# Entmax threshold search by paired bn_stats, with relus on ScalarE and GpSimd

## What was changed

The score rows of two heads (a duo) are read by one bn_stats of 512 values, the inner index stepping from one head to the other (1 KB apart), so that the even and odd statistics of the instruction are those of the two heads. There are four evaluations in place of five; the last two update tau by a longer formula that uses the evaluation before as well. The relus of evaluations 1 to 3 go to ScalarE (duos 0 and 1) and GpSimd (duos 2 and 3, as min and max with tau); VectorE keeps the bn_stats and the updates, which now cover both tiles of the pair in one chain of small operations. The final relu is done by ScalarE for 12 of the 16 heads of a pair, and by VectorE for 4. TensorE's slot order changes, with the transposes of the two tiles apart, and in the woven-in chunks the gate products wait for silu alone and the up products for the hidden product.

```diff
-NEWTON = 5
-ACT_HEADS = 4
-DVE_HEADS = MH - ACT_HEADS
+DUOS = MH // 2
+ACT_DUOS = 2
+POOL_DUOS = DUOS - ACT_DUOS
+FINAL_DUOS = 2
+FINAL_ACT = 2 * DUOS - FINAL_DUOS
+EVALS = 4
+NEWTON = 2
+SLOTS = 5
+SMALL_OPS = 54
+BIG = 3e38
...
+    def weigh(self, pool, n):
+        m, b = self.m, self.b
+        item, c = divmod(n, NCH)
+        rows, e = CHUNKS[c], item % 2
+        if c == 0:
+            pool.wait_ge(m.cwB_in[e], b * (64 * (ITEMS // 2)) + ((item - 1) // 2 * 64 + 64))
+        pool.wait_ge(m.silu_done, b * (ITEMS * NCH) + (n + 1))
+        pool.tensor_tensor(self.act_g[0:rows, n % 2, :], self.act_g[0:rows, n % 2, :], self.cwB[0:rows, e, c, :], ALU.mult) \
+            .then_inc(m.weighted_ready, 1)
+
     def gate_up(self, pe, n, c, e, idx, par):
         m, b = self.m, self.b
         if c == 0:
             pe.wait_ge(m.wgu_in[e], b * (16 * (5 - e)) + (idx * 16 + 16))
 
-        pe.wait_ge(m.hidden_ready, b * (ITEMS * NCH) + (n + (3 - self.lag)))
+        if self.lag == 2:
+            pe.wait_ge(m.hidden_ready, b * (ITEMS * NCH) + (n + 1))
         rows = CHUNKS[c]
         for which in range(2):
+            if self.lag == 1 and n > 0 and which == 0:
+                pe.wait_ge(m.silu_done, b * (ITEMS * NCH) + n)
+            if self.lag == 1 and which == 1:
+                pe.wait_ge(m.hidden_ready, b * (ITEMS * NCH) + (n + 2))
...
-        R = tile("R", [P, TB, MH, MN])
-        r = tile("r", [P, 2, DVE_HEADS, MN])
-        r_act = tile("r_act", [P, 2, ACT_HEADS, MN])
+        R = tile("R", [P, TB, DUOS, 2, MN])
+        r = tile("r", [P, 2, DUOS, 2, MN])
         wT = tile("wT", [P, TB, MH, NC, P])
         mx = tile("mx", [P, TB, MH])
         one_less_max = tile("one_less_max", [P, TB, MH])
         neg_tau = tile("neg_tau", [P, TB, MH])
-        bn = tile("bn", [P, TB, MH, 6])
-        halves = tile("halves", [P, TB, MH, 2, 2])
-        sums = tile("sums", [P, TB, MH, 2])
-        den = tile("den", [P, TB, MH])
-        num = tile("num", [P, TB, MH])
+        tau = tile("tau", [P, 2, MH])
+        bn = tile("bn", [P, 2, 2, DUOS, 6])
+        s2 = tile("s2", [P, 2, 2, MH])
+        sq, den, num, step, inv, u, w, z = (tile(n, [P, 2, MH]) for n in ("sq", "den", "num", "step", "inv", "u_m", "w_m", "z_m"))
...
+        @block.gpsimd
+        def _(pool):
+            pool_n = Tally(per_body=STEPS * 2 * (EVALS - 1) * 2 * POOL_DUOS)
+
+            def chunk(n):
+                if beside and NCH <= n < ITEMS * NCH:
+                    experts.weigh(pool, n)
+
+            def sweep(pair, k, s):
+                pool.wait_ge(m.tau_ready, b * (STEPS * 2 * EVALS) + (turn(s, pair) * EVALS + k))
+                pool.nop(nofuse=True)
+                for i in range(2):
+                    for j in range(ACT_DUOS, DUOS):
+                        for e in range(2):
+                            last = pool.tensor_scalar(r[:, i, j, e, :], R[:, pair[i], j, e, :], BIG, tau[:, i, 2 * j + e:2 * j + e + 1],
+                                                      ALU.min, ALU.max)
+                        last.then_inc(m.pool_relu, 1)
+                        pool_n.more()
+
+            for s in range(STEPS):
+                for pair in PAIRS:
+                    chunk(slot(s, pair, 0) - 1)
+                    chunk(slot(s, pair, 0))
+                    for k in range(1, EVALS):
+                        sweep(pair, k, s)
+                        chunk(slot(s, pair, k))
+            pool_n.check()
...
-                        for t in other:
-                            transpose_r(t, last_s)
-                    chunk(tick(s, pair, 0))
-                    for k in range(1, NEWTON):
-                        i, half = HALVES[k]
+                        transpose_r(other[0], last_s)
+                    up(slot(s, pair, 0))
+                    down(slot(s, pair, 0) - 1)
+                    if coming < STEPS:
+                        scores(other[0], coming, 0)
+                    up(slot(s, pair, 1))
+                    if last_s >= 0:
+                        transpose_r(other[1], last_s)
+                    down(slot(s, pair, 1) - 1)
+                    for k in range(2, SLOTS):
                         if coming < STEPS:
-                            scores(other[i], coming, half)
-                        chunk(tick(s, pair, k))
-                        if coming == STEPS and k == NEWTON - 2:
-                            for t in other:
-                                project(t)
+                            scores(other[(k - 1) // 2], coming, (k - 1) % 2)
+                        elif k < 4:
+                            project(other[k - 2])
+                        up(slot(s, pair, k))
+                        down(slot(s, pair, k) - 1)
...
+            def sweep(pair, k, s):
+                act.wait_ge(m.tau_ready, b * (STEPS * 2 * EVALS) + (turn(s, pair) * EVALS + k))
+                act.nop(nofuse=True)
+                for i in range(2):
+                    for j in range(ACT_DUOS):
+                        for e in range(2):
+                            last = act.activation(r[:, i, j, e, :], R[:, pair[i], j, e, :], ACT.Relu,
+                                                  bias=neg_tau[:, pair[i], 2 * j + e:2 * j + e + 1])
+                        last.then_inc(m.act_relu, 1)
+                        act_n.more()
+
+            def final(t, s, first):
+                act.wait_ge(m.tau_ready, b * (STEPS * 2 * EVALS) + (nth(s, t) // 2 * EVALS + EVALS))
+                act.nop(nofuse=True)
+                for j in range(first, DUOS):
+                    for e in range(2):
+                        last = act.activation(R[:, t, j, e, :], R[:, t, j, e, :], ACT.Relu, bias=neg_tau[:, t, 2 * j + e:2 * j + e + 1])
+                    last.then_inc(m.r_final_act, 1)
...
-                    chunk(tick(s, pair, 0) - 1)
+                    chunk(slot(s, pair, 0) - 1)
                     if last_s >= 0:
-                        for t in other:
-                            save_weights(t, last_s)
-                    for k in range(1, NEWTON):
-                        chunk(tick(s, pair, k) - 1)
-                        share(k, 0, pair, s)
-                        share(k, 1, pair, s)
-                        i, half = HALVES[k]
+                        final(other[0], last_s, FINAL_DUOS)
+                        save_weights(other[0], last_s)
+                    chunk(slot(s, pair, 0))
+                    if last_s >= 0:
+                        final(other[1], last_s, 0)
+                    for k in range(1, EVALS):
+                        sweep(pair, k, s)
+                        if k == 2 and last_s >= 0:
+                            save_weights(other[1], last_s)
                         if coming < STEPS:
-                            save_scores(other[i], coming, half)
-            for t in PAIRS[1]:
-                save_weights(t, STEPS - 1)
-            relus.check()
+                            save_scores(other[(k - 1) // 2], coming, (k - 1) % 2)
+                        chunk(slot(s, pair, k))
+                    if coming < STEPS:
+                        save_scores(other[1], coming, 1)
+            final(PAIRS[1][0], STEPS - 1, FINAL_DUOS)
+            save_weights(PAIRS[1][0], STEPS - 1)
+            final(PAIRS[1][1], STEPS - 1, 0)
+            save_weights(PAIRS[1][1], STEPS - 1)
...
+            def first_sums(pair, s):
+                for i, t in enumerate(pair):
+                    for j in range(DUOS):
+                        dve.wait_ge(m.R_ready, b * (NS * 4) + (2 + 4 * nth(s, t) + j + 1))
+                        dve.bn_stats(bn[:, 0, i, j, :], R[:, t, j, :, :].rearrange("p e n -> p n e")).then_inc(m.stats_done, 1)
+                        stats_n.more()
+
+            def sums(k):
+                for i, j in ORDER:
+                    if j < ACT_DUOS:
+                        dve.wait_ge(m.act_relu, act_n.value(b, act_n.more()))
+                    else:
+                        dve.wait_ge(m.pool_relu, pool_n.value(b, pool_n.more()))
+                    dve.bn_stats(bn[:, k % 2, i, j, :], r[:, i, j, :, :].rearrange("p e n -> p n e")).then_inc(m.stats_done, 1)
+                    stats_n.more()
+
+            def second_moment(pair, k):
+
+                bnv = bn[:, k % 2, :, :, :].rearrange("p i j (e q) -> p i (j e) q", e=2)
+                mean, spread = bnv[:, :, :, 1], bnv[:, :, :, 2]
+                dve.wait_ge(m.stats_done, stats_n.value(b, stats_n.n))
+                dve.nop(nofuse=True)
+                if k > 0:
+                    there = slice(2 * ACT_DUOS, MH)
+                    dve.tensor_tensor(mean[:, :, there], mean[:, :, there], neg_tau[:, pair[0]:pair[0] + 2, there], ALU.add).then_inc(m.small_done, 1)
+                    dve.wait_ge(m.small_done, small_n.value(b, small_n.more()))
+                dve.tensor_tensor(sq[:, :, :], mean, mean, ALU.mult).then_inc(m.small_done, 1)
+                dve.wait_ge(m.small_done, small_n.value(b, small_n.more()))
```

(205 more changed lines are left out.)

10 lines of the change are left out of this document (6 added, 4 removed).

## The program it belongs to

```python
def entmax15(x):
    x = (x - jnp.max(x, -1, keepdims=True)) / 2.0
    ...
    tau_star = jnp.take_along_axis(tau, support - 1, -1)
    return jnp.square(jnp.clip(x - tau_star, 0.0, None))
...
for _ in range(NUM_STEPS):                                  # 3
    scores = jnp.einsum('bhsd,hnd->bhsn', xi, K) * beta     # 8 heads, n = 256
    w = entmax15(scores)
    xi = jnp.einsum('bhsn,hnd->bhsd', w, V)
out = xi.transpose(0, 2, 1, 3).reshape(B, S, H * hd) @ Wo.T
...
x = x + attn_ref(layernorm(x), ...)
x = x + ffn_ref(layernorm(x), ...)    # causal attention, then 16 experts (top 6) and a shared one
```

## Where the time went without the edit

| | |
|---|---|
| time, median of 2 runs | 2401.18 us (2400.65 to 2401.71) |
| span of the profiled execution (its own time is not listed apart) | 2399.7 us |
| PE busy | 2088.2 us, 87% |
| DVE busy | 1573.1 us, 66% |
| ACT busy | 1375.4 us, 57% |
| POOL busy | 380.0 us, 16% |

### One profiled run, no edit

The page is one execution under the profiler, slowest core; times in us unless marked ns, Lnnn a source line. Parts: engine busy times, 40 slices in busy tenths (PEclk is TensorE's granted clock), DMA queues, the critical chain, the costliest instruction groups (busy, mean ns, idle before and its releaser), DMA issues. The chain is left out here.

```text
span 2399.7 us, 37380 instructions
## 1 busy us (share of the span) xinstructions
PE 2088.2 (87%) x9058; PEld 1512.0 (63%) x9058; DVE 1573.1 (66%) x5928; ACT 1375.4 (57%) x4669; POOL 380.0 (16%) x422
## 2 busy tenths in 40 slices
PE   5666669998899988998889978999899988999899
PEld 4545556777566666776656656777566656777555
DVE  4899965443999975442899994441799995443211
ACT  2789854442888863441778883442588884443110
POOL 0000003330011102330011101331011110432022
PEclk9766689999999999999999998999899998999899
DMA  2000001101121102101112202010212101100232
GB/s 90 1 1 1 1 22 60 39 20 37 56 61 61 49 10 75 39 26 38 44 43 65 68 9 77 33 39 0 75 49 61 61 19 64 40 33 13 79 102 87
DMA packets 58615, 105.04 MB, mean 44 GB/s; under 512 B 6800, under 2 KB 34064, under 8 KB 58448
## 3 DMA queue, kind: packets, MB, share of 16 engines
q1 hardware_dynamic: 48080, 92.76, 12.3%
q10 hardware_dynamic: 10368, 10.49, 1.3%
HBM read 101.00 MB, written 2.23 MB: 43 GB/s over the span
## 5 line engine op out<-in xcount | busy, mean ns | idle before, releaser
L375 PE MATMUL bank<-tT,wgu 128*128 128x512 f32 (+1 forms) x864 | 402.5, 610 | 26.9 <-DVE hidden L403 25.3
L375 PEld LDWEIGHTS bank<-tT,wgu 128*128 128x128 f32 (+1 forms) x864 | 155.8, 185 | 212.7 <-issue 169.1
L777 ACT ACTIVATE r_act_True<-R_True,neg_tau_True 128x256 f32<-128x256 f32 x576 | 286.1, 513 | 6.1 <-DVE neg_tau_True L895 6.1
L363 POOL TENSOR_TENSOR act_g<-act_g,cwB 128x512 f32<-128x512 f32 (+1 forms) x96 | 122.8, 1279 | 1042.8 <-ACT act_g L395 1042.8
L929 DVE BATCH_NORM_STATS2 bn_True<-r_True 128x6 f32<-128x256 f32 x576 | 233.4, 408 | 0.0
L783 ACT ACTIVATE r_act_True<-r_act_True 128x256 f32<-128x256 f32 x576 | 232.6, 419 | 0.0
L387 PE MATMUL bank<-wd,hidden 128*128 128x256 f32 (+1 forms) x864 | 208.7, 385 | 8.6 <-DVE hidden L403 8.6
L387 PEld LDWEIGHTS bank<-wd,hidden 128*128 128x128 f32 (+1 forms) x864 | 166.0, 193 | 79.0 <-issue 51.1
L920 DVE TENSOR_SCALAR r_True<-R_True,neg_tau_True 128x256 f32<-128x256 f32 x576 | 200.4, 348 | 3.5
L1025 POOL TENSOR_SCALAR prob_rest<-prob_rest,rinv_rest 128x128 f32<-128x128 f32 x192 | 137.1, 730 | 317.9 <-DVE rinv_rest L1192 317.9
L678 PE MATMUL bank<-fold_G,wT_True 128*128 128x256 f32 x768 | 173.6, 379 | 0.0
(11 more groups left out here) (266 smaller groups left out, 4517.2 us busy)
## 6 DMA issues: line engine op xcount, KB each, us to landing
wgu<-in_wgu SPq DMA_DIRECT2D x36, 704.0 KB, 4.1
wqkv_rest<-in_wqkv SPq DMA_DIRECT2D x48, 384.0 KB, 2.9
wd<-in_wd SPq DMA_DIRECT2D x36, 256.0 KB, 2.8
cwB<-cw_dram SPq DMA_DIRECT2D x32, 256.0 KB, 3.3
wqkv_first<-in_wqkv SPq DMA_DIRECT2D x16, 384.0 KB, 3.0
cwB<-cw_dram SPq DMA_DIRECT2D x32, 192.0 KB, 4.3
wo_rest<-in_wo ACTq DMA_DIRECT2D x3, 2048.0 KB, 10.7
cwB<-cw_dram SPq DMA_DIRECT2D x32, 160.0 KB, 3.8
```

Of the source, the lines that this page charges most:

```text
L363: pool.tensor_tensor(self.act_g[0:rows, k % 2, :], self.act_g[0:rows, k % 2, :], self.cwB[0:rows, e, c, :], ALU.mult) \
L375: last = pe.matmul(self.ps[self.banks[par][which]][0:rows, :], self.wgu[:, e, which, k, c * P:c * P + rows], m.tT[:, k, :], start=(k == 0) ...
L777: act.activation(r_act[:, i, j, :], R[:, t, u, :], ACT.Relu, bias=neg_tau[:, t, u:u + 1], accum_out=sums[:, t, u, 0:1]).then_inc(m.act_rel ...
```

## Forecast, written ahead of the run

VectorE and TensorE were taken to bind the memory stages. 18 turns with experts gain about 0.5 us each (9), 6 first-stage turns about 4 each (24); 2401 - 33 gives about 2368 us, range 2325 to 2420.

## On the chip

New time over old: 1.0491, so slower.

The changed kernel takes 2517.75 us (2517.13 to 2518.37) against 2401.18 us: ratio 1.0491, 95% interval 1.0464 to 1.0518. It is slower, where 2368 us within 2325 to 2420 was forecast.

The account below looks back on a forecast made before the run.

Parts of the forecast that it names:

- VectorE's work per turn: Memory-stage turns: VectorE needs about 42 us with experts and 39 without, at 0.61 us per bn_stats of 512 values.
- Two chunks close together at the turn's end: Expert chunks on VectorE: the second waits for gate, silu and weighting, so some 2 to 3 us come back.
- ScalarE and GpSimd have room for their relus: Memory stages: both engines were taken to have room for the relus handed to them; no size given.
- TensorE's floor: Turns with experts: chunks, score quarters and transposes make 44.4 us against 46, gaining at most 1.6, about 0.5 expected.
- First stage: Its 6 turns of about 44 us, bound by VectorE, were to give about 4 us each, 24 in all.
- The rival of the prediction: 1 KB step or GpSimd's relus slow bn_stats to 0.75 us: 2455 us; slower by over 2% had chance 0.16.

## Review

### Why the prediction was wrong

The change made the kernel 4.9% slower (2517.75 against 2401.18 us), and the main cause is one place in ScalarE's program order. Once a turn, TensorE transposes the weights of the pair's second tile into two PSUM banks, which ScalarE copies out. These copies stand behind the relus of evaluation 2, and those wait for the threshold of evaluation 1. TensorE, which has both transpose banks full, waits for the copies, in a turn with experts 7.5 us and in one of the first stage 10.7, and then, in the turn with experts that was read closely, runs at half clock (granted 0.50) for some 5 us. Twenty of the 24 turns have such copies. The transposes' waits for copies were 6.0 us in the whole run before and are 194.8 after. VectorE then waits 9 to 11 us for the next scores. With the copies moved ahead of the relus, and nothing else altered, the kernel took 2354.85 us: 163 us less than the change, and 1.9% less than before (ratio 0.9814). These waits were then 43.9 us in all. That time lies inside the predicted range: this one wait was the miss, and the other terms were off by less, in part against each other.

- **VectorE's work per turn** was forecast at about 42 us with experts, 0.61 us for a bn_stats of 512 values among it. Nearly right: with the copies moved a turn has 39.0 us of it, and 40.5 with the gaps between its dependent small operations; eight bn_stats take 4.9 us. The small operations take about 10.5 us from their first to their last, where 12.5 were forecast.
- **Two chunks close together at the turn's end** were to cost VectorE 2 to 3 us of waiting. Right: VectorE waits 3.0 us for GpSimd's weighting once a turn.
- **The step that failed** is "ScalarE and GpSimd have room for their relus". They have room (ScalarE is busy 28 of 57 us), but a sum of busy time says nothing of the order. ScalarE had new work waiting for a threshold put ahead of old work that TensorE needs. The prediction weighed no wait of TensorE for ScalarE at all, and let TensorE's waits stay at some 0.3 us a chunk. The runs showed one wait of 7.5 us in a turn in its place, and about 2.6 more through the clock.
- **TensorE's floor** was forecast at 44.4 us a turn. Right: 44.3 us busy at clock 1.00 with the copies moved. But the floor was used as if TensorE would run on. Even with the copies moved a turn is 47.7 us: TensorE still waits 2.7 us a turn for hidden products. The turn before was taken as 46 us from the first turn alone; the later ones are 49.1, so there was more to gain than the 0.5 us stated: 1.4 came with the copies moved.
- **First stage**: 44.4 us a turn, forecast 4 less. It became 51.2; with the copies moved it is 41.0, a gain of 3.4. But for the wait, the forecast of a turn was about right; the whole stage then gained 15.4 us (280.0 to 264.5) where 24 were forecast, since its end grew.
- **The rival of the prediction**, bn_stats slowed by the 1 KB step or by GpSimd's relus beside them, is out as far as it was seen. With a 4-byte step eight bn_stats took 4.83 us against 4.89, and the kernel 2519.86 us. Beside GpSimd's relus, which ran along with them for 1.7 us, eight took 4.93 us in the changed kernel, and 4.90 without relus beside them; a longer overlap was not measured. The Trainium skill, "SBUF — State Buffer", Door 1: The DMA port swizzle, states 16-byte lines and a penalty for each access that crosses to a new one. This measurement shows at most 0.1 us in 4.9 for VectorE's bn_stats of float32, and the measurement decides.
- **Filling VectorE's wait** is not the cure: with the eight bn_stats put into it the kernel still took 2493.91 us. TensorE's 7.5 us stayed, and in a turn of 55.0 us TensorE was busy for 46.0 and VectorE for 39.2. Moving TensorE's transposes behind a down product and one more quarter of the scores, with ScalarE left alone, gave 2383.35 us.

A second part of the loss, for which the prediction had no term, is at the end of each memory stage. From the last threshold to the last output add of the first stage it took 22.2 us before (332.45 to 354.65) and 29.8 after (350.83 to 380.67): ScalarE now does most final relus in series with the copies, and VectorE's four stand behind an output add that waits for TensorE. This is read from the traces and argued from the order; no run took it by itself. With the copies of the turns moved it was still there (29.6 us in the first stage, 310.16 to 339.71), so that kernel gained in spite of it.

### What to carry to other kernels

When work is handed to an engine with spare time, look at what stands behind it in that engine's order, and at who waits for that: copies that free PSUM for TensorE belong ahead of anything that waits for a result not yet computed. Where two engines wait on each other, find the one with the least time to spare: giving TensorE its wait back gained 163 us here, filling VectorE's gained 24. Take the length of a period from one in the middle, not from the first.

### What was not expected of the hardware

After an idle stretch of 7.4 us the granted clock was 0.50 for the next 5.2 us, and eight down products took 3.62 us instead of 1.89. In all 15 turns with experts that have this wait, of 7.5 to 9.4 us, the eight transposes behind it took 1.94 us, where they took 1.04 in front of it. The long wait of TensorE in a turn with experts cost a third more than its length (2.6 us on 7.5).

Shorter waits came out both ways. Before the change TensorE waited 2.6 us for the final relus in the turns read here. Behind one such wait its 32 transposes took 6.97 us:

```profile
693.60 6.97 PE L697 MATMUL bank<-ident,R_True 128*128 128x128 f32 x32 [2.63 <-DVE R_True L939]
693.60:700.57 6.97, 6.97 (x33) 5.80 (x34) 6.97 (x26) 4.15 (x7) 0.00 (x0) 0.57 0.00 1
```

Behind another, of 2.56 us (840.86 to 846.10), they took 5.24 us with their small waits, at 1.00. In the kernel with later transposes a wait of 2.29 us was followed, in one turn with experts of twelve, by a granted clock of 0.54 from the gate and up products on:

```profile
713.26:715.90 2.64, 2.64 (x6) 1.14 (x5) 2.54 (x6) 2.26 (x6) 0.00 (x0) 0.54 0.00 0
```

So the eight transposes right behind a short wait, at 1.09 to 1.11 us in these two kernels, do not tell that the clock stayed up.
